# DLRM tower on one core: first lay-out interleaved with the rows of V, last dense product moved to the front

**Trace summary.** The page is one execution under the profiler, slowest core; times in us unless marked ns, Lnnn a source line. Parts: engine busy times, 40 slices in busy tenths (PEclk is TensorE's granted clock), DMA queues, the critical chain, the costliest instruction groups (busy, mean ns, idle before and its releaser), DMA issues.

```text
span 144.2 us, 5295 instructions
## 1 busy us (share of the span) xinstructions
PE 135.9 (94%) x2284; PEld 117.8 (82%) x2284; DVE 94.1 (65%) x284; ACT 86.0 (60%) x185; POOL 81.2 (56%) x81
## 2 busy tenths in 40 slices
PE   5999994998899899999989999999999998999993
PEld 5866662566899689968979998799999998999991
DVE  3797995999999999879997673994875020000000
ACT  4979478579666298764369963026989226360132
POOL 4777877777888788777878777777820000000000
PEclk9999999689999999999999999999999999999999
DMA  4999763101000511611015110000410000310000
GB/s 100 305 272 324 210 228 88 18 9 16 14 13 17 113 30 40 125 24 16 14 18 122 19 27 14 14 14 18 115 28 12 0 7 5 82 36 14 7 0 1
DMA packets 10780, 9.12 MB, mean 63 GB/s; under 512 B 3238, under 2 KB 9443, under 8 KB 10756
## 3 DMA queue, kind: packets, MB, share of 16 engines
q1 hardware_dynamic: 7924, 6.65, 17.3%
q0 software_dynamic: 2400, 1.23, 5.5%
q10 hardware_dynamic: 432, 0.88, 1.9%
HBM read 6.99 MB, written 0.00 MB: 48 GB/s over the span
## 4 chain that ended last, share of the span: by engine, by line
PE 82%; ACT 6%; DVE 6%; DMA 2%; issue 2%; ACTq 0%
PE bank L449 19%; PE bank L479 16%; PE bank L372 11%; PE bank L431 8%; PE bank L397 7%; PE bank L527 4%; ACT diag L620 4%; PE bank L474 4%; PE bank L462 3%; PE bank L502 2%; DMA w_sb<-in_w 2%; PE bank L503 2%; DVE wgt L795 2%; PE bank L535 1%; PE bank L543 1%
## 5 line engine op out<-in xcount | busy, mean ns | idle before, releaser
L345 POOL DMA_INDIRECT emb<-in_tbl,idx x75 | 80.5, 1073 | 23.9 <-issue 22.6
L573 ACT ACTIVATE sums<-bank 128x432 f32<-128x432 f32 x32 | 16.8, 534 | 20.6 <-PE bank L449 20.4
L620 ACT ACTIVATE diag<-emb_t 32x256 f32<-32x256 f32 (+1 forms) x48 | 24.1, 502 | 0.4
L479 PE MATMUL bank<-sums,wgt 128*128 128x128 f32 x208 | 23.9, 275 | 0.0
L479 PEld LDWEIGHTS bank<-sums,wgt 128*128 128x128 f32 x208 | 23.5, 192 | 0.0
L397 PE MATMUL bank<-w_pairs,sums 128*128 128x352 f32 x52 | 17.8, 501 | 2.0 <-ACT v_or_prod L661 1.9
L795 DVE TENSOR_TENSOR v_or_prod<-v_or_prod 128x40 f32<-128x40 f32 (+19 forms) x71 | 18.2, 337 | 0.3
L397 PEld LDWEIGHTS bank<-w_pairs,sums 128*128 128x128 f32 x52 | 10.6, 207 | 8.6 <-ACT v_or_prod L661 2.5
L449 PE MATMUL bank<-diag,v_or_prod 128*32 128x108 f32 x512 | 15.4, 263 | 0.4 <-issue 0.4
L661 ACT ACTIVATE v_or_prod<-bank 128x352 f32<-128x352 f32 x26 | 11.6, 465 | 6.2 <-PE bank L397 4.3
L449 PE MATMUL bank<-diag,prod 128*32 128x108 f32 (+1 forms) x384 | 14.1, 262 | 1.1 <-ACT diag L620 1.1
(11 more groups left out here) (99 smaller groups left out, 190.9 us busy)
## 6 DMA issues: line engine op xcount, KB each, us to landing
sums<-sums_raw SPq DMA_DIRECT2D x8, 160.0 KB
emb<-in_tbl,idx POOLq DMA_INDIRECT x75, 2.8
wt<-in_W_top SPq DMA_DIRECT2D x2, 512.0 KB, 10.7
ids_row<-in_ids_of SPq DMA_DIRECT2D x3, 320.0 KB, 6.7
sums<-in_w_t SPq DMA_DIRECT2D x1, 640.0 KB, 7.0
gram<-sums_raw SPq DMA_DIRECT2D x40, 8.0 KB
table_sb<-in_tbl SPq DMA_DIRECT2D x4, 140.0 KB
sums<-in_w_t ACTq DMA_DIRECT2D x1, 512.0 KB
```

The costliest lines, as they stand in the source:

```text
L345: nc.gpsimd.indirect_dma_start(out=emb[:, q, f * K:(f + 1) * K], out_offset=None, in_=tables[ORDER[f]], in_offset=bass.IndirectOffsetOnAxi ...
L479: mm = nc.tensor.matmul(z2_bank[:, 0:P], wgt1[:, l, :], sums1[:, l, :], start=False, stop=(l == F - 1))
L573: nc.scalar.activation(sums1[:, :, n * G1 * NG:(n + 1) * G1 * NG].rearrange("p l (t g) -> p l t g", g=NG), sum1_banks[n % 3][:, 0:G1 * W1] ...
L620: last = nc.scalar.activation(diag[rows, q % 2, :, l0:l0 + n, g].rearrange("p t f b -> p f t b"), fields(rows), ACT.Copy)
```

**Timings so far.**

| what | value |
|---|---|
| median of 3 runs | 147.09 us |
| time of the profiled execution | 146.02 us |
| its span | 144.2 us |
| TensorE (PE) busy | 135.9 us (94%) |
| weight loads (PEld) busy | 117.8 us (82%) |
| VectorE (DVE) busy | 94.1 us (65%) |
| ScalarE (ACT) busy | 86.0 us (60%) |
| GpSimd (POOL) busy | 81.2 us (56%) |
| share of PE in the chain that ended last | 82% |
| mean granted clock of TensorE | 0.988 |

**Task.**

```python
e  = stack([tbl_f[ids[:, f]] for f in range(26)], axis=1)      # 512 x 26 x 32
x1 = einsum('bik,bjk,hij->bhk', e, e, W1) + b1[None, :, None]   # h = 128
x2 = einsum('bik,bjk,hij->bhk', x1, e, W2) + b2[None, :, None]
z  = sum(concatenate([x1, x2], axis=1), axis=-1)                # 512 x 256
h  = concatenate([z, dense_ctx], axis=1)                        # 512 x 272
h  = maximum(h @ W_top1 + b_top1, 0)                            # 512
h  = maximum(h @ W_top2 + b_top2, 0)                            # 256
y  = h @ W_top3
```

**Modification.** Five things change. (1) `lay(0, 0)` is cut into its six pieces, one behind each of V's rows 18 to 23. (2) The dense product takes all four quarters in the front; ScalarE copies it out (`copy_dense`), the first part ahead of the lists and three more between the copies of `list_one`; VectorE no longer copies any of it. In the tail the eight dense matmuls go, VectorE adds the copied product to the others, and ScalarE takes the relu of the sum. (3) Quarter 1 gets seven fields by one-hot products, not five, the last two of them first. (4) `fold_v` does the rows of the last group first, and `turn_weights` and `z_of` take those rows first. (5) The loads of the rows for quarter 2 and of the perceptron's weights wait for the first list; `ones_of(1)` stands ahead of `second_group(0)`.

```diff
-MARKED = (NALL, NS, NALL, NALL)
+MARKED = (NALL, NALL - 1, NALL, NALL)
-FETCH_AT, LAY_AT = 8, 16
+FETCH_AT, LAY_AT = 8, 18
...
+        def in_order(q):
+            n = len(marked(q))
+            return [*range(NS, n), *range(NS)] if q == 1 else list(range(n))
...
             load_rows(1)
+            sp.wait_ge(sum1_filled, 1)
             load_rows(2)
...
-                for j, f in enumerate(marked(q)):
+                for j in in_order(q):
...
+                    if q == 1 and j == NS:
+                        pe.wait_ge(d_out, M1)
...
             for m in range(M1):
-                nc.tensor.matmul(bank[4 + m][:, 0:(NQ - 1) * P], wt1_d[:, m * P:(m + 1) * P],
-                                 dense[:, 0:NQ - 1].rearrange("p q s -> p (q s)"), start=True, stop=True).then_inc(d_filled, 1)
+                nc.tensor.matmul(bank[4 + m][:], wt1_d[:, m * P:(m + 1) * P], dense[:].rearrange("p q s -> p (q s)"),
+                                 start=True, stop=True).then_inc(d_filled, 1)
...
             def turn_weights():
                 pe.wait_ge(ident_made, 1)
-                pe.wait_ge(d_out_late, M1 - 1)
-                pe.wait_ge(sum2_out, T2)
-                pe.wait_ge(v_folded, 2)
+                pe.wait_ge(masked_ready, until(1) + len(marked(1)) - NS)
                 for n, (sources, _, _) in enumerate(turns):
+                    if n == 0:
+                        pe.wait_ge(v_folded, 2)
+                    if n == UNFOLDED:
+                        pe.wait_ge(v_folded, 4)
...
-                if q == NQ - 1:
-                    mlp_first_of_dense()
...
+            def copy_dense(m):
+                act.wait_ge(d_filled, M1)
+                nc.scalar.activation(dense_last(m), bank[4 + m][:, (NQ - 1) * P:], ACT.Identity, bias=bt1[:, m:m + 1])
+                nc.scalar.activation(dense_h1[:, m, :], bank[4 + m][:, 0:(NQ - 1) * P], ACT.Identity,
+                                     bias=bt1[:, m:m + 1]).then_inc(d_out, 1)
...
-                    lay(0, 0)
                 act.wait_ge(v_filled, l + 1)
                 nc.scalar.activation(at(vmat, l * NCOL, (1, NCOL)), bank[l % 4][:, 0:NCOL], ACT.Copy).then_inc(v_out, 1)
+                if LAY_AT <= l < LAY_AT + 2 + NG:
+                    lay_piece(0, 0, l - LAY_AT)
...
                         copy_sum1(q, n)
+                        if q == 0 and n % 2 and n < 2 * M1 - 1:
+                            copy_dense(n // 2 + 1)
...
             for m in range(M1):
-                act.wait_ge(h1_filled, NQ + m)
-                nc.scalar.activation(h1_sb[:, m, :], h1_out(NQ - 1, m), ACT.Relu,
-                                     bias=bt1[:, m:m + 1]).then_inc(h1_ready, 1)
+                act.wait_ge(h1_summed, NQ + m)
+                nc.scalar.activation(h1_sb[:, m, :], h1_sb[:, m, :], ACT.Relu).then_inc(h1_ready, 1)
...
             first_group(0)
+            ones_of(1)
             second_group(0)
             last_group(0)
-            ones_of(1)
-            for m in range(1, M1):
-                dve.wait_ge(d_filled, m + 1)
-                nc.vector.tensor_scalar(dense_h1[:, m, :], bank[4 + m][:, 0:(NQ - 1) * P], bt1[:, m:m + 1], None,
-                                        ALU.add).then_inc(d_out_late, 1)
-            fold_v(False)
-            fold_v(True)
+            fold_v()
...
+            dve.wait_ge(h2_filled, NQ - 1)
+            for m in range(M1):
+                dve.wait_ge(h1_filled, NQ + m)
+                nc.vector.tensor_tensor(h1_sb[:, m, :], h1_out(NQ - 1, m), dense_last(m), ALU.add).then_inc(h1_summed, 1)
```

More of the change, by code:

```diff
@@ L144, in build @@
         masked_0, masked_1, masked_2 = (a[:, o:o + n * RP * K].rearrange("p (f b k) -> p f b k", f=n, b=RP) for a, o, n in (
-            (wgt1[:].rearrange("p a c -> p (a c)"), 0, NALL), (emb_t[:].rearrange("p a f t -> p (a f t)"), 0, NS),
+            (wgt1[:].rearrange("p a c -> p (a c)"), 0, NALL), (emb_t[:].rearrange("p a f t -> p (a f t)"), 0, MARKED[1]),
             (v_or_prod_1, SQ * NP, NALL)))
@@ L193, in build @@
         d_out = sem("d_out")
-        d_out_late = sem("d_out_late")
         h1_summed = sem("h1_summed")
@@ L252, in build @@
         three = [w1_pairs[:, UV:UV + ROWS3], w1_pairs[:, UV + ROWS3:NCOL]]
+        ONE_ORDER = [*range(A0, F + 1, 4), *range(0, A0, 4)]
         turns = [(sources[i:i + 4], wgt, i)
-                 for sources, wgt in ((both, wgt2), (three, wgt3), (one, wgt1)) for i in range(0, len(sources), 4)]
+                 for sources, wgt, order in ((both, wgt2, range(0, HALF2, 4)), (three, wgt3, (0,)), (one, wgt1, ONE_ORDER))
+                 for i in order]
+        UNFOLDED = len(turns) - A0 // 4
         def columns_of(src):
@@ L270, in h1_out, with dense_last @@
             return bank[m][:, 0:P] if q == NQ - 1 else h1_bank[:, m * P:(m + 1) * P]
+        def dense_last(m):
+            return dense[:, m, :]
         def h2_out(q, m):
@@ L370, in candidates_of @@
                         pe.wait_ge(z2_ready, q - 1)
-                    n = ROWS[f] // RP
+                    n = ROWS[SMALL[j]] // RP
                     nc.tensor.matmul(candidates(q, j), hot_of_quarter[q][0:n, j * P:(j + 1) * P], table_sb[0:n, j],
@@ L475, in z_of @@
                 pe.wait_ge(sum1_out, (q + 1) * T1)
[L476 to L479, removed]
+                for l in (*range(A0, F), *range(A0)):
+                    if q == 0 and l < A0 and l % 4 == 0:
+                        pe.wait_ge(turned_out, UNFOLDED + l // 4 + 1)
+                    mm = nc.tensor.matmul(z2_bank[:, 0:P], wgt1[:, l, :], sums1[:, l, :], start=False, stop=(l == A0 - 1))
                 mm.then_inc(z2_filled, 1)
-                if q == NQ - 1:
-                    mlp_first_of_dense()
                 pe.wait_ge(gram_moved, 16 * GRAM_MOVES * (q + 1))
@@ L504, in mlp_first, with mlp_first_last @@
                 mm.then_inc(h1_filled, 1)
-            def mlp_first_of_dense():
+            def mlp_first_last():
                 pe.wait_ge(sum2_out, NQ * T2)
                 pe.wait_ge(sum1_out, NQ * T1)
-                for m in range(M1):
-                    nc.tensor.matmul(h1_out(NQ - 1, m), wt1_d[:, m * P:(m + 1) * P], dense[:, NQ - 1, :], start=True, stop=False)
-            def mlp_first_last():
                 pe.wait_ge(z2_ready, NQ)
                 for m in range(M1):
-                    nc.tensor.matmul(h1_out(NQ - 1, m), wt1[:, 1, m * P:(m + 1) * P], z_sb[:, 1, :], start=False, stop=False)
+                    nc.tensor.matmul(h1_out(NQ - 1, m), wt1[:, 1, m * P:(m + 1) * P], z_sb[:, 1, :], start=True, stop=False)
                 pe.wait_ge(z1_ready, NQ)
@@ L603, in copy_y, with lay_piece @@
                                      y_out.rearrange("o (t g) -> o t g", g=NG), ACT.Copy).then_inc(y_ready, 1)
-            def lay(q, c):
+            def lay_piece(q, c, i):
                 n, l0 = N_OF[c], (U0, V0, A0)[c]
@@ L613, in columns, with lay @@
                     return at(prods[q % 2], 2 * o, (2, n), (2 * NP, SQ // 2), (1, 2))
[L615 to L621, removed]
+                if i == 0:
+                    return nc.scalar.activation(columns(RAW + l0), fields(slice(0, P)), ACT.Copy)
+                if i == 1:
+                    return nc.scalar.activation(columns(LIST1[c]), fields(slice(0, P)), ACT.Square)
+                g = i - 2
+                rows = slice(g * SQ, (g + 1) * SQ)
+                return nc.scalar.activation(diag[rows, q % 2, :, l0:l0 + n, g].rearrange("p t f b -> p f t b"),
+                                            fields(rows), ACT.Copy)
+            def lay(q, c):
+                for i in range(int(c == 2), 2 + NG):
+                    last = lay_piece(q, c, i)
                 return last
@@ L666, in _ @@
             act.wait_ge(hot_ready, 1)
-            act.wait_ge(d_filled, 1)
-            nc.scalar.activation(dense_h1[:, 0, :], bank[4][:, 0:(NQ - 1) * P], ACT.Identity, bias=bt1[:, 0:1]).then_inc(d_out, 1)
+            copy_dense(0)
             for q in range(NQ):
@@ L801, in relu_h1 @@
                 if q == 0:
-                    dve.wait_ge(d_out, 1)
-                    dve.wait_ge(d_out_late, M1 - 1)
+                    dve.wait_ge(d_out, M1)
                 h1 = h1_sb[:].rearrange("p m s -> p (m s)")
@@ L817, in fetch @@
                     dve.wait_ge(last_diag_ready, 1)
-                for j, f in enumerate(marked(q)):
-                    dve.wait_ge(candidates_filled, until(q) + j + 1)
+                for i, j in enumerate(in_order(q)):
+                    dve.wait_ge(candidates_filled, until(q) + i + 1)
                     nc.vector.tensor_tensor(masked[:, j], candidates(q, j).rearrange("p (b k) -> p b k", k=K),
-                                            at(mask[:, f - OF, q], 0, (1, RP), (0, K)), ALU.mult).then_inc(masked_ready, 1)
+                                            at(mask[:, SMALL[j] - OF, q], 0, (1, RP), (0, K)), ALU.mult).then_inc(masked_ready, 1)
```

(36 more changed lines are left out.)

**Estimate beforehand.** TensorE was taken to set the time from the first list on, ScalarE when that list starts. Front 0.5 us plus tail 0.5 us gave 147.09 - 1.0, about 146.0 us, range 144.2 to 147.4.

**Effect.** The kernel now needs 3.2% more time.

The changed kernel takes 151.04 us (median of 4 runs, 150.36 to 151.93) against 147.09 us; the ratio is 1.032, 95% interval 1.019 to 1.045. Each ratio here and in the experiments uses only the runs within 1.5% of the fastest of the same kernel, so it is not the ratio of the two medians. The forecast was 146.0 us: the kernel became slower. The profiled execution took 150.36 us with a span of 148.6 us, 4.4 us more than before.

What follows compares the result with a forecast made beforehand.

Steps and rivals of the forecast that it cites:

- First list sooner by 2.1 us, near 34.4 us: Front: spreading the pieces over rows 18 to 23 fills ScalarE and removes TensorE idle time; first list 2.1 us earlier.
- 1.2 us given back to two more fields: Quarter 1, before the weights are turned: four more candidate matmuls cost TensorE about 1.2 us.
- 0.4 us to the dense copies: Front: dense copies between those of the lists hold ScalarE up, costing the lists that follow 0.4 us.
- Tail shorter by 0.5 us: Tail: eight dense matmuls leave the path (0.89 us in the chain), VectorE's add enters (about 0.35 us); worth 0.5 us.
- The sum, 1.0 us less: Whole kernel: front worth 0.5 us plus tail worth 0.5 us, with quarters 1 to 3 only shifting.
- the time of the front: Up to turning the weights: 2.1 us gained, less 1.2 for candidates and 0.4 for dense copies, worth 0.5 us.
- The strongest way to the other side: Front: TensorE keeps the low clock, list no earlier, candidates and adds stay; about 148.3 us, no separate chance given.

**Why the prediction was wrong.**

The main cause: the change makes the load queue wait for the first list before it fetches quarter 2's rows and the perceptron's weights. These 1.5 MB then travel just when TensorE's next 16 KB of instructions are due; the packet that brings them starts at 44.75 us, not near 39 us, and TensorE stands still for 5.00 us in the middle of the second lists (the short matmuls between the first lists and the candidates of quarter 1). With this wait alone taken out the kernel took 144.91 us, 1.0% less than the old kernel; with this wait alone put into the old kernel, that took 152.01 us, 3.3% more.

- **First list sooner by 2.1 us, near 34.4 us:** right. ScalarE's work was spread between V's rows, where ScalarE is now busy for 2.89 and 2.94 of two stretches of 3 us, and the list started at 34.09 us (34.47 with the wait taken out).
- **1.2 us given back to two more fields, 0.4 us to the dense copies:** the first about right, the second too large. With the wait taken out the candidates took 3.98 us in the chain against 2.89, 1.1 more; the two kinds of list together took 9.71 us against 9.58, 0.1 more, so the dense copies were mostly hidden. The transposes of the weights started 0.8 us sooner; 0.5 had been forecast.
- **Tail shorter by 0.5 us:** right. With the wait taken out, the time from the end of the last quarter's large product to the start of the last copy went from 6.27 to 5.82 us, 0.45 less.
- **The sum, 1.0 us less:** right for the terms in it, measured from the profiled execution of the old kernel: with the wait taken out the span was 1.2 us shorter. But that execution had a low clock in the front and a mean granted clock of 0.988. Of 19 runs of the old kernel ten had 0.987 or 0.988 and a median of 147.5 us; the other nine had 0.998 or more and a median of 145.7 us, and from those down to 144.91 us it is only 0.8 us. All ten runs without the wait had 0.998 or more.
- **Where it failed:** the time of the front was forecast as 2.1 us for the earlier list less 1.2 for the candidates less 0.4 for the copies, 0.5 us gained. The moved loads, the fifth part of the change, got no term: they were put at nothing without a reason. No engine waits for their data until some 20 us later (quarter 2's rows are first read at 57.68 us, the weights at 72.39 us), yet they cost some 6 us: 5.00 of standstill, 0.9 in the rest of the second lists, which ran at half the clock (2.50 us for what is left of them, 1.60 where the clock stayed up), and 0.4 in the candidates behind them (4.45 us against 4.05).
- **The strongest way to the other side** was a low clock kept through the front by ScalarE's pace. It did not happen: the granted clock was 1.00 from 25 to 31 us, where it had been 0.71 and 0.72. The clock did fall, but around the end of the standstill. (The 148.3 us given for this case is not the sum of its terms: the forecast with the 2.1 us taken back is 148.1.)

The Trainium skill, "Runtime: NRT & Kernel Launch", section "Instruction fetch mechanics", says that an engine's instructions are refilled in blocks of 16 KiB, 256 instructions, over a DMA queue that the sequencer drives itself, and that the cost of crossing a block is mostly hidden. The trace agrees on the block (18 packets of 16 KB for some 4,600 records of TensorE) and, in the old kernel, on its being hidden in the second lists. It does not agree once bulk loads run beside it: 5.00 us in the open.

**What to carry to other kernels.**

A load that nobody waits for is not free: where it stands decides what it collides with, and in a kernel of thousands of small matmuls the instruction stream is one of the users of the DMA engines. When a wait is reported as "issue", with no semaphore behind it, look in the view of the DMA queues for the instruction packet that ends just ahead of the restart. Keep bulk loads out of the stretch in which the most instructions per us are used up; there a packet has the least time to arrive: in the old kernel the second lists use up 384 records in 3.07 us.

**What was not expected of the hardware.**

TensorE stopped behind exactly 705 of its records in all four kernels with loads behind the wait, whatever the time, and restarted 1.2 to 1.5 us after the packet had landed. In the kernel before, the packet was only about 2 us ahead of need: it had landed at 42.2 us, 482 records in, and record 705 came near 44.5 us. With the 1.2 to 1.5 us that TensorE took to restart elsewhere, about 1 us of that is to spare. With the wait taken out of the changed kernel it had landed 1.7 us ahead of need (at 40.69 us, against 42.40), so there even less is to spare. Smaller stops of the same kind are in the old kernel too. Its chain, from 70 us on:

```profile
73.23 0.40 issue
...
122.12 0.48 issue
```

They lie behind records 1729 and 4033 of TensorE, that is 4 and 13 times 256 behind 705, and end 1.4 us after a packet of instructions has landed (at 72.23 and 121.17 us). That makes the same cause likely there; no run was made to test it.

In the profiled executions a stop of 2.73 us left the granted clock at 1.00, and those of 3.26, 5.00 and 5.14 us were each followed by a stretch at 0.50, the lower of the two levels, 1.2 GHz. The length of the stop alone does not tell: in the front of the old kernel a pause of only 1.95 us, ended at 25.09 us, was followed by such a stretch from 26.28 us. Nor was it the same in every run: with the rows and half of the weights behind the wait, one of four runs had a mean granted clock of 1.000.
